# Cross-attention and a block-scaled feed-forward layer on one core: the root ahead of the mask, four exponent buffers, outputs gathered at each pass's end

## The chip, the cores and the metric

The kernel runs on one core of a Trainium2 chip. The metric is device microseconds of one execution, the median of three runs. Names of engines in the profile: PE does matmuls (PEld is its weight load), DVE is the vector engine, ACT the scalar engine, POOL is GpSimd, SP issues most DMAs. Each engine has its own in-order program; semaphores tie them together.

## The reference

Four batches of 256 tokens with 512 features, in float32, go through a cross-attention with a residual and a feed-forward layer with a residual:

```python
x = x + xattn(layernorm(x), ctx, ctx, mask)     # 32 heads of 16, 8 key/value groups, 64 context rows
x = x + ffn(layernorm(x), w1, w3, w2)           # 512 -> 1792 -> 512
# xattn: softmax(q k^T / 4 + mask) v, mask of 256 x 64 shared by batches and heads
# ffn:   y = (silu(x w1^T) * (x w3^T)) w2^T; each 128 x 128 block of a weight has its own scale
```

The activations are scaled and scaled back by blocks, which leaves them as they are up to rounding.

## The kernel before, in words

**Passes, steps, slots.** Each batch is one pass of the feed-forward layer, four in all. A pass has 14 steps, one for each 128 of the 1792 hidden features, 56 steps in all. A step `n` on PE (lines 541 to 551) is a gate product, an up product (`hidden_half`, 12 matmuls each) and the output product of step `n - 2` (`output_step`, 12 matmuls, `LAG = 2`). Every float32 operand is split into a rounded part (`_hi`) and a rest (`_lo`), and a product is the sum hi hi, hi lo, lo hi. Between the products stand places called slots: `3n`, `3n + 1`, `3n + 2`. The attention of the next batch is cut into pieces and put into these slots by tables that were written out by hand (`OCTET_AT`, `NORM_AT` and what is derived from them, lines 97 to 106). All engines follow the same tables, each in its own order.

**One step through the engines.** The gate product goes to ACT (`th`, a tanh, L864), then DVE (`tg`, `gate`, L694); the up product to DVE (`h`, `hidden`, L702), then ACT (`h_hi`, L873) and POOL (`h_lo`, `low_hidden`, L998). There is one PSUM bank for the gate and one for the up product, so the next gate product waits for `tg` and the next up product for `h`.

**Attention in slots.** A batch has four groups of eight heads, called octets here (`q`). An octet at slot `at` has its scores on PE at `at` (L467, L471), the maxima on DVE at `at + 1` (L664 to L670), a transpose of the maxima (L676) and a subtraction (L677) on DVE at `at + 2`, the exponent on ACT at `at + 4` (L803), sums and values on PE at `at + 5` (L483, L486), the weighing on DVE (L683 to L690) and the addition to the stream on POOL (L953). Within a slot's third DVE first does `gate` (third 1) or `hidden` (third 2), then the attention, then its share of the weights. `NORM_AT` places a normalisation: the slot where PE turns the stream, and the slot where PE turns it back; in between come DVE's statistics (L608, L610), POOL's roots (`roots_of`, L938 to L943) and DVE's scaling (L630). After the turn back ACT takes the high part (L798) and DVE the low part (L636).

**Weights.** In the first pass each weight tile is loaded by SP, scaled by ACT (L836), rounded by ACT (L843) or DVE (L717), and the rest is made by POOL (L966). A tile of one kind (gate, up, output) in one step is called a piece. Nine pieces are made before the steps begin (`early`, L982, L983 on POOL). Nine steps' tiles stay in a ring, and the passes run through the chunks to and fro, so later passes load less.

**Start.** The first batch's attention runs ahead of step 0, in two halves of 128 tokens. PE computes the scores once with tokens along the partitions, to find the maxima (`token_masks`, `token_scores`; DVE L643), and once with context rows along them (`half_masks`, `half_scores`, `half_shift`). The mask is brought in by a matmul with a selection matrix. `half_exponent` on ACT has three buffers for four exponents. Filler matmuls (`warm`, L338) stand where PE would idle.

Of the kernel before, what the change touches and what calls it, by code (L numbers as in the profile page):

```python
# [13 lines left out]
P = 128  # L14
# [6 lines left out]
TILE = 128  # L21
# [11 lines left out]
ATTS = 4  # L33

# [62 lines left out]
OCTET_AT = {OCTS * b + o: [5, SLOTS + 1, 2 * SLOTS + 1][b - 1] + 7 * o for b in range(1, B) for o in range(OCTS)}  # L97

MASKED = [q for q in OCTET_AT if q >= 2 * OCTS and q % OCTS]
SCORE = {at: q for q, at in OCTET_AT.items()}  # L100
WEIGHT = {at + 4: q for q, at in OCTET_AT.items()}
VALUE = {at + 5: q for q, at in OCTET_AT.items()}
NORM_AT = {(1, 0): (None, 4), (1, 1): (34, 38), (2, 0): (35, 41), (2, 1): (SLOTS + 30, SLOTS + 35),
# [9 lines left out]
def build(nc, xq, xr, kd, vd, mask, sel, scales, w1, w3, w2, out):  # L113
    with ExitStack() as ctx:
# [35 lines left out]
        tops = sb("tops", [P, 2, 4, 4, 8])  # L150

        mask_sums = tops[:, :, :, :, :].rearrange("p j r k z -> p (j r k z)")
        e = sb("e", [P, 3, 4, S])
# [7 lines left out]
        att = sb("att", [P, ATTS, S])  # L161
# [35 lines left out]
        sums_done = sem("sums_done")  # L197
        mask_done = sem("mask_done")
# [43 lines left out]
        def half_exp(j, i):  # L242

            return FOURS[j][:, :, i * S:(i + 1) * S], e[:, (2 * j + i) % 3, :, :]
# [5 lines left out]
        def t_bank(b, which, j, turned=False):  # L250

            if b == 0:
                return f_ps[:, 2 + j, :]
            if (b, which) == (1, 0) and turned:
                return f_ps[:, j, :]
            return s_ps[:, 2 + j, :] if which == 0 else s_ps[:, j, :]
# [77 lines left out]
        def _(pe):  # L334
# [51 lines left out]

            def half_scores(j):


                banks = FOURS[j]  # L390
                at = slice(j * TILE, (j + 1) * TILE)
                if j == 0:

                    pe.wait_ge(top_max, 1)
                    half_masks(j, 0)
                    half_masks(j, 1)
                pe.wait_ge(top_max, 2 + j)
                pe.transpose(banks[:, 3, 0:P], tops[:, j, :, :, :].rearrange("p r k z -> p (r k z)"), ident[:, :]).then_inc(top_turned, 1)
                for r in range(2 - 2 * j, 4):
                    if r == 3:  # L400
                        pe.wait_ge(rows_done, j + 1)
                    half_masks(j, r)
                for o in range(OCTS):
                    for r in range(4):
                        last = pe.matmul(banks[:, r, o * TILE:(o + 1) * TILE], keys(0, o, r), xn[32 * r:32 * r + 32, o, at],
                                         start=False, stop=False, skip_group_check=True)
                last.then_inc(s_done, 2)
# [35 lines left out]
            def sum_turn_input(j):  # L443

                for o in range(OCTS):
                    last = pe.matmul(t_bank(0, 1, j)[:, o * P:(o + 1) * P], xs[:, o, tokens(0, j)], ident[:, :],
                                     start=(o == 0), stop=False, skip_group_check=True)
                last.then_inc(xs_read, 1)

            def sum_turn_attention(j):  # L450
                pe.wait_ge(a_done, 2 * j + 2)
                for o in range(OCTS):
                    last = pe.matmul(t_bank(0, 1, j)[:, o * P:(o + 1) * P], att[:, o, j * TILE:(j + 1) * TILE], ident[:, :],
                                     start=False, stop=(o == OCTS - 1), skip_group_check=True)
                last.then_inc(x_turned, 1)
# [19 lines left out]
            def values(q):  # L475
                b, o = divmod(q, OCTS)
                if o == 0:
                    pe.wait_ge(in_v[b], 16 * 4)
                pe.wait_ge(e_done, q + 1)
                dst = s_ps[:, 3, :]  # L480

                for r in range(4):
                    pe.matmul(dst[32 * r:32 * r + 32, S:2 * S], ones_p[:, :, :].rearrange("p w d -> p (w d)"),  # L483
                              e[:, q % 3, r, :], start=True, stop=True)
                for r in range(4):
                    last = pe.matmul(dst[32 * r:32 * r + 32, 0:S], vp[:, b, o, :], e[:, q % 3, r, :], start=True, stop=True)  # L486
                last.then_inc(v_done, 1)
# [12 lines left out]
            def hidden_half(n, kind):  # L500
                b, k = n // CHUNKS, LOAD_OF[n]
                ring = LOADS[k][1]
                if kind == 0 and n % CHUNKS == 0:
                    pe.wait_ge(xn_hi_done, 2 * (b + 1))
                    pe.wait_ge(xn_lo_done, 2 * (b + 1))
                if n == 0:
                    pe.wait_ge(a_done, OCTS)
                if k >= AHEAD:
                    pe.wait_ge(w_hi_done[kind], k + 1 - AHEAD)
                pe.wait_ge(w_lo_done[kind], k + 1)  # L510
                if n > 0:
                    pe.wait_ge([tg_done, h_done][kind], n)
                dst = [g_ps, u_ps][kind][:, 0:S]
                for o in range(OCTS):
                    pe.matmul(dst, w_hi[:, ring, kind, o, :], xn_hi[:, b % 2, o, :], start=(o == 0), stop=False)  # L515
                    pe.matmul(dst, w_lo[:, ring, kind, o, :], xn_hi[:, b % 2, o, :], start=False, stop=False)  # L516
                    last = pe.matmul(dst, w_hi[:, ring, kind, o, :], xn_lo[:, b % 2, o, :], start=False, stop=(o == OCTS - 1))  # L517
                last.then_inc([g_done, u_done][kind], 1)
# [22 lines left out]
            def step(n):  # L541
                hidden_half(n, 0)
                if n < STEPS - CHUNKS:
                    attention(3 * n)
                hidden_half(n, 1)
                if n < STEPS - CHUNKS:
                    attention(3 * n + 1)
                if n >= LAG:
                    output_step(n - LAG)
                if n < STEPS - CHUNKS:  # L550
                    attention(3 * n + 2)
# [10 lines left out]
            token_masks(1, [f_ps[:, r, :] for r in range(2)])  # L562
# [5 lines left out]
            token_masks(1, [f_ps[:, r, :] for r in range(2, 4)])  # L568
            token_scores(1)
            half_scores(0)  # L570
            half_shift(0)
# [22 lines left out]
        def _(dve):  # L594
# [76 lines left out]

            def subtract(q):

                shifted = e[:, q % 3, :, :]
                dve.wait_ge(v_done, q - 2)
                link(dve.transpose(shifted.rearrange("p x (a c) -> p (x a) c", c=32), maxs[:, :].unsqueeze(2).broadcast_to([P, 32, 32])))  # L676
                dve.tensor_tensor(shifted, s_ps[:, :, 0:S], shifted, ALU.subtract).then_inc(m_done, 1)  # L677
# [48 lines left out]
            def attention(slot):  # L726
# [4 lines left out]
                if slot - 2 in SCORE:  # L731
                    subtract(SCORE[slot - 2])
# [33 lines left out]
            token_maxima(1)  # L766
            for m in ROUNDED_EARLY:
                early_round(m)
# [16 lines left out]
        def _(act):  # L785
# [15 lines left out]
            def exponent(q):  # L801
                act.wait_ge(m_done, q - OCTS + 1)
                act.activation(e[:, q % 3, :, :], e[:, q % 3, :, :], ACT.Exp, scale=SCALE).then_inc(e_done, 1)  # L803

            def half_exponent(j, i):
                act.wait_ge(sh_done, 2 * j + 2)
                if (j, i) == (1, 1):
                    act.wait_ge(v_done, 1)
# [11 lines left out]
            def masks_of(q):  # L820

                act.wait_ge(m_done, q - OCTS)
                act.activation(s_ps[:, 0:3, 0:S], mask_sums.unsqueeze(1).broadcast_to([P, 3, S]), ACT.Copy).then_inc(masks_in, 1)

            def last_mask_of(q):

                act.wait_ge(a_done, q)
                act.activation(s_ps[:, 3, 0:S], mask_sums, ACT.Copy).then_inc(masks_in, 1)
# [30 lines left out]

            def step(n):  # L860
                for third in range(3):
# [9 lines left out]
                    if third == 0 and n > 0:  # L871
                        act.wait_ge(h_done, n)
                        act.activation(h_hi[:, (n - 1) % H_BUFS, :], h[:, (n - 1) % 2, :], ACT.Copy).then_inc(h_hi_done, 1)  # L873
# [16 lines left out]
            first_half(0, 1)  # L890
            act.wait_ge(in_scl, 16)
# [4 lines left out]
            act.activation(mask_sums, mask_raw[:, :], ACT.Copy, scale=1.0 / SCALE).then_inc(mask_scaled, 1)  # L896
            act.wait_ge(mask_scaled, 1)
# [9 lines left out]
            act.wait_ge(h_done, STEPS)  # L907
            act.activation(h_hi[:, (STEPS - 1) % H_BUFS, :], h[:, (STEPS - 1) % 2, :], ACT.Copy).then_inc(h_hi_done, 1)

        @block.gpsimd  # L910
        def _(pool):
# [89 lines left out]
            def step(n):  # L1001
                for third in range(3):
                    if third == 1 and n > 0:
                        low_hidden(n - 1)
                    if n < STEPS - CHUNKS:
# [17 lines left out]
            pool.wait_ge(sel_done, 1)  # L1023
            pool.wait_ge(const_act, 1)
            pool.tensor_tensor(mask_split[T:P, :], mask_raw[T:P, :], mask_split[T:P, :].bitcast(F32), ALU.subtract).then_inc(mask_done, 1)
            pool.wait_ge(mask_done, 1)
            for k in range(2):
                root_of(k)
            pool.wait_ge(in_scl, 16)
            pool.tensor_scalar(scl[:, :, 2, :], scl[:, :, 2, :], 0.5, None, ALU.mult).then_inc(scl_done, 1)  # L1030
            for m in range(7):
                early(m)
            root_of(2)
            root_of(3)
            early(7)
            early(8)
# [3 lines left out]
            low_hidden(STEPS - 1)  # L1040
# [57 lines left out]
```

## Time and profile before

| | |
|---|---|
| three runs | 327.55, 328.07, 328.49 us, median 328.07 |
| the profiled execution | 328.14 us, of which 326.1 are the span from first to last instruction |
| granted TensorE clock | 1.000 |
| busy: PE, DVE, ACT, POOL | 312.1, 196.9, 191.5, 183.2 us |
| means: `th`, `tg`, `h`, `h_hi`, `h_lo` | 0.38, 0.42, 0.42, 0.41, 0.74 us |
| means: exponent of an octet, `maxima`' first part | 1.06, 1.25 us |
| means: scaling a piece (4 x 0.39, overlapped), rest of a piece on POOL | 1.27, 1.29 us |
| POOL's six instructions for a root pair | 2.2 us (101.04 to 103.24) |

Busy time of PE is from modelled ends of matmuls that overlap, so the interval from start to start says more than the length of one. A row of a timeline has the start in us from the span's beginning, the length in us, engine, line, operation, output and inputs, count, and in brackets the idle time just before it with what ended it.

### The profile page before, as it was taken

How to read it: one execution, taken by the hardware profiler on the slowest of the kernel's cores; microseconds unless marked ns; L12 is line 12 of the kernel's file. 1: busy time of each engine (PE TensorE's matmuls, PEld its weight loads, DVE VectorE, ACT ScalarE, POOL GpSimd, SP SyncE). 2: the span in 40 equal slices, each digit the busy share in tenths (PEclk: the TensorE clock that was granted, in tenths of full speed). 3: DMA queues.
4: the chain of work that ended last, by engine and by line, in shares of the span. 5: the costliest groups of instructions: out<-in, count | busy, mean ns of one | idle time of the engine just before them, and what ended most of it. 6: DMA issues, size and time to landing. Idle time of an engine off the chain costs nothing.

```text
span 326.1 us, 7455 instructions
## 1 busy us (share of the span) xinstructions
PE 312.1 (96%) x2807; PEld 285.9 (88%) x2807; DVE 196.9 (60%) x397; ACT 191.5 (59%) x533; POOL 183.2 (56%) x226
## 2 busy tenths in 40 slices
PE   7899888999999799999999999999999999999995
PEld 3577777988889798998999998998999999999995
DVE  3648768876969456767866556867865232332232
ACT  2585798888796225658664415657665215666630
POOL 3576897596967611455548611455558413556640
PEclk9999999999999999999999999999999999999999
DMA  5827264657442301122131301122132202233002
GB/s 135 277 37 227 65 168 111 176 159 193 142 139 73 123 2 64 34 88 65 45 97 41 123 2 64 34 77 60 63 96 80 83 2 98 73 89 96 2 0 66
DMA packets 30674, 29.14 MB, mean 89 GB/s; under 512 B 12976, under 2 KB 19504, under 8 KB 30640
## 3 DMA queue, kind: packets, MB, share of 16 engines
q1 hardware_dynamic: 29552, 28.54, 30.0%
q8 instruction: 23, 0.38, 0.5%
q10 hardware_dynamic: 1088, 0.13, 0.3%
q14 instruction: 11, 0.09, 0.1%
HBM read 26.56 MB, written 2.10 MB: 88 GB/s over the span
## 4 chain that ended last, share of the span: by engine, by line
PE 76%; DVE 12%; ACT 6%; issue 3%; DMA 1%; POOL 1%; SPq 1%; DVEq 0%; POOLq 0%; ACTq 0%
PE f_ps L515 14%; PE f_ps L516 13%; PE f_ps L517 13%; PE f_ps L534 7%; PE f_ps L535 7%; PE f_ps L536 7%; ACT w_raw L836 3%; PE s_ps L471 2%; PE s_ps L483 2%; DVE max L664 2%; DVE e L676 2%; PE s_ps L486 1%; PE s_ps L350 1%; PE s_ps L359 1%; DMA e<-mask_dram 1%
## 5 line engine op out<-in xcount | busy, mean ns | idle before, releaser
L515 PE MATMUL f_ps<-xn_hi,w_hi 128*128 128x256 f32 x448 | 128.8, 287 | 4.2 <-issue 2.6
L516 PE MATMUL f_ps<-xn_hi,w_lo 128*128 128x256 f32 x448 | 126.5, 282 | 0.0
L517 PE MATMUL f_ps<-xn_lo,w_hi 128*128 128x256 f32 x448 | 126.5, 282 | 0.0
L966 POOL TENSOR_TENSOR w_lo<-w_raw,w_hi 128x512 fp32r<-128x512 f32 x78 | 100.3, 1292 | 35.6 <-DVE w_hi L717 35.5
L836 ACT ACTIVATE w_raw<-w_raw,scl 128x128 f32<-128x128 f32 x344 | 107.2, 390 | 1.4 <-DMA w_raw<-w_dram 1.4
L515 PEld LDWEIGHTS f_ps<-xn_hi,w_hi 128*128 128x128 f32 x448 | 84.8, 189 | 11.5 <-issue 10.5
L516 PEld LDWEIGHTS f_ps<-xn_hi,w_lo 128*128 128x128 f32 x448 | 84.3, 188 | 0.0
L517 PEld LDWEIGHTS f_ps<-xn_lo,w_hi 128*128 128x128 f32 x448 | 84.1, 188 | 0.0
L998 POOL TENSOR_TENSOR h_lo<-h,h_hi 128x256 fp32r<-128x256 f32 x56 | 41.3, 737 | 66.6 <-ACT h_hi L873 64.3
L694 DVE SCALAR_TENSOR_TENSOR tg<-th,f_ps 128x256 f32<-128x256 f32 x56 | 23.5, 419 | 73.9 <-ACT th L864 73.9
L534 PE MATMUL f_ps<-h_hi,w_hi 128*128 128x256 f32 x224 | 64.2, 287 | 0.0
L535 PE MATMUL f_ps<-h_lo,w_hi 128*128 128x256 f32 x224 | 63.3, 283 | 0.0
L536 PE MATMUL f_ps<-h_hi,w_lo 128*128 128x256 f32 x224 | 63.2, 282 | 0.0
L864 ACT ACTIVATE th<-f_ps 128x256 f32<-128x256 f32 x56 | 21.2, 379 | 56.0 <-PE f_ps L517 55.9
L534 PEld LDWEIGHTS f_ps<-h_hi,w_hi 128*128 128x128 f32 x224 | 42.7, 191 | 3.3 <-issue 3.3
L536 PEld LDWEIGHTS f_ps<-h_hi,w_lo 128*128 128x128 f32 x224 | 42.8, 191 | 0.0
L535 PEld LDWEIGHTS f_ps<-h_lo,w_hi 128*128 128x128 f32 x224 | 42.7, 191 | 0.0
L717 DVE TENSOR_REDUCE w_hi<-w_raw 128x512 fp32r<-128x512 f32 x52 | 35.3, 679 | 3.3 <-ACT w_raw L836 3.0
L873 ACT ACTIVATE h_hi<-h 128x256 fp32r<-128x256 f32 x55 | 22.5, 408 | 18.0 <-DVE h L702 18.0
L702 DVE TENSOR_TENSOR h<-tg,f_ps 128x256 f32<-128x256 f32 x56 | 23.4, 418 | 13.1 <-PE f_ps L517 11.9
L803 ACT ACTIVATE e<-e 128x1024 f32<-128x1024 f32 x12 | 12.7, 1060 | 15.8 <-DVE e L677 15.8
L664 DVE TRANSPOSE_TENSOR_REDUCE max<-s_ps 128x32 f32<-128x1024 f32 x12 | 15.0, 1249 | 7.9 <-PE s_ps L471 7.6
(129 smaller groups left out, 313.4 us busy)
## 6 DMA issues: line engine op xcount, KB each, us to landing
w_raw<-w_dram SPq DMA_DIRECT2D x87, 256.0 KB, 2.7
xs<-xr_dram SPq DMA_DIRECT2D x8, 256.0 KB, 4.1
out_dram<-xs SPq DMA_DIRECT2D x8, 256.0 KB, 2.2
kt<-kd_dram SPq DMA_DIRECT2D x28, 32.0 KB, 2.6
vp<-vd_dram SPq DMA_DIRECT2D x16, 16.0 KB, 2.5
e<-sel_dram SPq DMA_DIRECT2D x2, 64.0 KB, 2.7
kt<-kd_dram ACTq DMA_DIRECT2D x4, 32.0 KB, 3.1
e<-mask_dram SPq DMA_DIRECT2D x1, 128.0 KB, 3.9
```

The lines of the kernel that those rows point to most:

```text
L515: pe.matmul(dst, w_hi[:, ring, kind, o, :], xn_hi[:, b % 2, o, :], start=(o == 0), stop=False)
L516: pe.matmul(dst, w_lo[:, ring, kind, o, :], xn_hi[:, b % 2, o, :], start=False, stop=False)
L517: last = pe.matmul(dst, w_hi[:, ring, kind, o, :], xn_lo[:, b % 2, o, :], start=False, stop=(o == OCTS - 1))
L534: pe.matmul(y, w_hi[:, ring, 2, o, :], hi, start=fresh, stop=False, skip_group_check=True)
L535: pe.matmul(y, w_hi[:, ring, 2, o, :], lo, start=False, stop=False, skip_group_check=True)
L536: last = pe.matmul(y, w_lo[:, ring, 2, o, :], hi, start=False, stop=(n % CHUNKS == CHUNKS - 1), skip_group_check=True)
L694: dve.scalar_tensor_tensor(out=tg[:, :], in0=th[:, :], scalar=1.0, in1=g_ps[:, 0:S], op0=ALU.add, op1=ALU.mult).then_inc(tg_done, 1)
L702: dve.tensor_tensor(h[:, n % 2, :], tg[:, :], u_ps[:, 0:S], ALU.mult).then_inc(h_done, 1)
L717: dve.tensor_reduce(w_hi[:, slot, kind, :, :], w_raw[:, kind, k % RAW, :, :].unsqueeze(3), AX.X, ALU.max).then_inc(w_hi_done[kind], 1)
L836: act.activation(raw[:, o, :], raw[:, o, :], ACT.Copy, scale=scl[:, LOADS[k][0], kind, o:o + 1]).then_inc(wd_done[kind], 1)
L966: pool.tensor_tensor(w_lo[:, slot, kind, :, :], w_raw[:, kind, k % RAW, :, :], w_hi[:, slot, kind, :, :].bitcast(F32), ALU.subtract).then_ ...
L998: pool.tensor_tensor(h_lo[:, n % H_BUFS, :], h[:, n % 2, :], h_hi[:, n % H_BUFS, :].bitcast(F32), ALU.subtract).then_inc(h_lo_done, 1)
```

## The change

- POOL: `root_of(0)` stands ahead of the mask's low part; in the start the order of `early` and `root_of(2)`, `root_of(3)` changes from seven pieces ahead of the roots to six.
- PE: all four mask products of the second token half come after the first token scores; the transposes of the maxima get a function of their own (`half_rows`), and half 1's is issued ahead of half 0's shift. Two of half 1's four mask products become one DVE instruction (`masks_half`) that fills the banks.
- `e` has four buffers (`EXPS`), the fourth exponent's wait for `v_done` is gone, `mask_sums` has a tile of its own.
- The turn back of batch 0 goes to banks of `s_ps`, and a pass's first gate product does its four low-token matmuls last, with the wait for `xn_lo` in front of them only.
- Batch 1's octets move by one slot (5 to 6), the turns of (1, 1) and (2, 0) by one and the turn back of (1, 1) from 38 to 40; the transpose (`SPREAD`) and the subtraction (`SUBTRACT`) get tables of their own: where `at + 2` is a step's second third, the subtraction comes a slot later.
- Outputs: the first two steps of a pass have none; the last step of a pass has three.

```diff
-OCTET_AT = {OCTS * b + o: [5, SLOTS + 1, 2 * SLOTS + 1][b - 1] + 7 * o for b in range(1, B) for o in range(OCTS)}
+OCTET_AT = {OCTS * b + o: [6, SLOTS + 1, 2 * SLOTS + 1][b - 1] + 7 * o for b in range(1, B) for o in range(OCTS)}
+SPREAD = {at + 2: q for q, at in OCTET_AT.items()}
+SUBTRACT = {at + 2 + ((at + 2) % 3 == 1): q for q, at in OCTET_AT.items()}
-NORM_AT = {(1, 0): (None, 4), (1, 1): (34, 38), (2, 0): (35, 41), (2, 1): (SLOTS + 30, SLOTS + 35),
+NORM_AT = {(1, 0): (None, 4), (1, 1): (35, 40), (2, 0): (36, 41), (2, 1): (SLOTS + 30, SLOTS + 35),
...
+            def half_rows(j):
+                if j == 0:
+                    pe.wait_ge(top_max, 1)
+                    half_masks(0, 0)
+                    half_masks(0, 1)
+                pe.wait_ge(top_max, 2 + j)
+                pe.transpose(FOURS[j][:, 3, 0:P], tops[:, j, :, :, :].rearrange("p r k z -> p (r k z)"), ident[:, :]).then_inc(top_turned, 1)
+
             def half_scores(j):
...
+                half_masks(j, 2)
+                pe.wait_ge(rows_done, j + 1)
+                half_masks(j, 3)
+                if j == 1:
+                    pe.wait_ge(masks_half, 1)
...
             def hidden_half(n, kind):
...
-                if kind == 0 and n % CHUNKS == 0:
+                first = kind == 0 and n % CHUNKS == 0
+                if first:
                     pe.wait_ge(xn_hi_done, 2 * (b + 1))
-                    pe.wait_ge(xn_lo_done, 2 * (b + 1))
...
-                    last = pe.matmul(dst, w_hi[:, ring, kind, o, :], xn_lo[:, b % 2, o, :], start=False, stop=(o == OCTS - 1))
+                    if not first:
+                        last = pe.matmul(dst, w_hi[:, ring, kind, o, :], xn_lo[:, b % 2, o, :], start=False, stop=(o == OCTS - 1))
+                if first:
+                    pe.wait_ge(xn_lo_done, 2 * (b + 1))
+                    for o in range(OCTS):
+                        last = pe.matmul(dst, w_hi[:, ring, kind, o, :], xn_lo[:, b % 2, o, :], start=False, stop=(o == OCTS - 1))
...
                 hidden_half(n, 1)
                 if n < STEPS - CHUNKS:
                     attention(3 * n + 1)
-                if n >= LAG:
+                if n % CHUNKS >= LAG:
                     output_step(n - LAG)
+                if n % CHUNKS == CHUNKS - 1 and n < STEPS - 1:
+                    for m in range(n - LAG + 1, n + 1):
+                        output_step(m)
...
-            token_masks(1, [f_ps[:, r, :] for r in range(2)])
...
-            token_masks(1, [f_ps[:, r, :] for r in range(2, 4)])
+            token_masks(1, [f_ps[:, r, :] for r in range(4)])
             token_scores(1)
+            half_rows(0)
             half_scores(0)
+            half_rows(1)
             half_shift(0)
             half_scores(1)
...
+            def spread(q):
+                shifted = e[:, q % EXPS, :, :]
+                dve.wait_ge(v_done, q - EXPS + 1)
+                link(dve.transpose(shifted.rearrange("p x (a c) -> p (x a) c", c=32), maxs[:, :].unsqueeze(2).broadcast_to([P, 32, 32])))
...
-                if slot - 2 in SCORE:
-                    subtract(SCORE[slot - 2])
+                if slot in SPREAD:
+                    spread(SPREAD[slot])
+                if slot in SUBTRACT:
+                    subtract(SUBTRACT[slot])
...
+            dve.wait_ge(mask_scaled, 1)
+            dve.wait_ge(top_max, 3)
+            dve.tensor_scalar(f_ps[:, 0:2, :].rearrange("p r (o t) -> p (r o) t", o=OCTS),
+                              mask_sums[:, TILE:2 * TILE].unsqueeze(1).broadcast_to([P, 2 * OCTS, TILE]), 1.0, None,
+                              ALU.mult).then_inc(masks_half, 1)
...
-                if (j, i) == (1, 1):
-                    act.wait_ge(v_done, 1)
...
-                    if third == 0 and n > 0:
-                        act.wait_ge(h_done, n)
-                        act.activation(h_hi[:, (n - 1) % H_BUFS, :], h[:, (n - 1) % 2, :], ACT.Copy).then_inc(h_hi_done, 1)
+                    if third == 0 and n % CHUNKS:
+                        high_hidden(n - 1)
+                    if third == 2 and n % CHUNKS == CHUNKS - 1:
+                        high_hidden(n)
...
+            root_of(0)
+            pool.wait_ge(ln_root, 1)
             pool.wait_ge(const_act, 1)
             pool.tensor_tensor(mask_split[T:P, :], mask_raw[T:P, :], mask_split[T:P, :].bitcast(F32), ALU.subtract).then_inc(mask_done, 1)
             pool.wait_ge(mask_done, 1)
-            for k in range(2):
-                root_of(k)
+            root_of(1)
...
-            for m in range(7):
+            for m in range(6):
                 early(m)
             root_of(2)
             root_of(3)
-            early(7)
-            early(8)
+            for m in range(6, EARLY):
+                early(m)
             roots_of(1, 0)
```

`high_hidden(n)` is the two lines that it replaces, for step `n`; POOL's `low_hidden` moves with it.

## Rows read from the trace of the kernel before

**Rows 1.** The page: busy time of the engines, and the chain that ended last by engine.

```profile
PE 312.1 (96%) x2807; PEld 285.9 (88%) x2807; DVE 196.9 (60%) x397; ACT 191.5 (59%) x533; POOL 183.2 (56%) x226
...
PE 76%; DVE 12%; ACT 6%; issue 3%; DMA 1%; POOL 1%; SPq 1%; DVEq 0%; POOLq 0%; ACTq 0%
```

**Rows 2.** Waits of PE: line, releaser, us in total, times, longest.

```profile
PE f_ps L515 <- issue: 2.6, 3, 1.7
...
PE f_ps L515 <- DVE h L702: 1.4, 2, 1.0
...
PE s_ps L483 <- ACT e L803: 0.5, 2, 0.2
```

**Rows 3.** Timelines of PE and POOL, the first 9 us.

```profile
1.42 3.17 PE L338 MATMUL s_ps<-h 128*128 128x512 bf16 x7 [1.42 <-POOL max L1012]
...
7.05 0.72 POOL L1025 TENSOR_TENSOR mask_split<-e,mask_split 64x256 fp32r<-64x256 f32 x1 [3.33 <-ACT mask_split L885]
...
8.38 0.58 POOL L927 TENSOR_TENSOR root<-ve,nhalf 128x1 f32<-128x1 f32 x1
```

**Rows 4.** Timelines of DVE and PE, 15 to 20 us.

```profile
15.24 2.28 DVE L643 TENSOR_REDUCE tops<-f_ps 128x32 f32<-128x2048 f32 x1
...
18.59 1.18 PE L383 MATMUL f_ps<-mask_split,sel_p 128*128 128x512 f32 x4
```

**Rows 5.** Timelines of ACT, PE, DVE and POOL, 23 to 38 us.

```profile
23.32 1.02 ACT L810 ACTIVATE e<-f_ps 128x1024 f32<-128x1024 f32 x1 [0.47 <-PE s_ps L439]
...
33.91 1.03 PE L338 MATMUL s_ps<-h 128*128 128x512 bf16 x4
35.53 0.36 PE L515 MATMUL f_ps<-xn_hi,w_hi 128*128 128x256 f32 x1 [0.59 <-issue]
...
34.74 0.69 DVE L636 TENSOR_TENSOR xn_lo<-f_ps,xn_hi 128x512 fp32r<-128x512 f32 x1 [0.30 <-ACT xn_hi L798]
...
34.31 0.62 POOL L982 CAST w_hi<-w_raw 128x512 fp32r<-128x512 f32 x1
...
37.14 0.24 POOL L938 TENSOR_SCALAR ve<-mv 128x2 f32<-128x2 f32 x1 [0.85 <-DVE mv L610]
```

**Rows 6.** Timelines of DVE and PE, 39 to 52 us.

```profile
39.63 1.52 DVE L630 TENSOR_SCALAR x_tok<-f_ps,mv,rstd 128x512 f32<-128x512 f32 x2
...
41.66 0.41 DVE L694 SCALAR_TENSOR_TENSOR tg<-th,f_ps 128x256 f32<-128x256 f32 x1
...
51.18 0.41 DVE L702 TENSOR_TENSOR h<-tg,f_ps 128x256 f32<-128x256 f32 x1
...
43.41 0.74 PE L467 MATMUL s_ps<-mask_split,sel_p 128*128 128x256 f32 x4 [1.00 <-ACT xn L791]
...
51.73 0.36 PE L515 MATMUL f_ps<-xn_hi,w_hi 128*128 128x256 f32 x1 [0.99 <-DVE h L702]
```

**Rows 7.** ACT and PE timelines, then a window: length, busy by engine, clock, DMA.

```profile
90.38 1.06 ACT L803 ACTIVATE e<-e 128x1024 f32<-128x1024 f32 x1 [2.69 <-DVE e L677]
...
108.09 0.36 PE L515 MATMUL f_ps<-xn_hi,w_hi 128*128 128x256 f32 x1 [1.73 <-issue]
...
100.00:112.00 12.00, 10.01 (x83) 9.62 (x82) 8.83 (x19) 4.59 (x14) 9.95 (x19) 1.00 0.31 97
```

**Rows 8.** Timelines of PE and DVE, 117 to 124 us.

```profile
117.93 0.39 PE L534 MATMUL f_ps<-h_hi,w_hi 128*128 128x256 f32 x1
...
119.47 0.28 PE L515 MATMUL f_ps<-xn_hi,w_hi 128*128 128x256 f32 x1
...
120.91 0.28 PE L515 MATMUL f_ps<-xn_hi,w_hi 128*128 128x256 f32 x1
...
118.07 1.25 DVE L664 TRANSPOSE_TENSOR_REDUCE max<-s_ps 128x32 f32<-128x1024 f32 x1 [0.73 <-PE s_ps L471]
...
121.73 1.23 DVE L677 TENSOR_TENSOR e<-s_ps,e 128x1024 f32<-128x1024 f32 x1
122.87 0.41 DVE L694 SCALAR_TENSOR_TENSOR tg<-th,f_ps 128x256 f32<-128x256 f32 x1
```

More of the change, by code:

```diff
@@ L33 @@
 ATTS = 4
+EXPS = 4
 def chunk_of(n):
@@ L148, in build @@
         maxs = sb("maxs", [P, 32])
-        tops = sb("tops", [P, 2, 4, 4, 8])
-        mask_sums = tops[:, :, :, :, :].rearrange("p j r k z -> p (j r k z)")
-        e = sb("e", [P, 3, 4, S])
+        att = sb("att", [P, ATTS, S])
+        tops = att[:, 3, :].rearrange("p (j r k z) -> p j r k z", j=2, r=4, k=4)
+        mask_sums = sb("mask_sums", [P, S])
+        e = sb("e", [P, EXPS, 4, S])
         mask_raw = e[:, 1, 0, :]
@@ L160, in build @@
         rows = sb("rows", [P, S])
-        att = sb("att", [P, ATTS, S])
         scl = sb("scl", [P, CHUNKS, 3, OCTS])
@@ L197, in build @@
         sums_done = sem("sums_done")
+        masks_half = sem("masks_half")
         mask_done = sem("mask_done")
@@ L242, in half_exp @@
         def half_exp(j, i):
-            return FOURS[j][:, :, i * S:(i + 1) * S], e[:, (2 * j + i) % 3, :, :]
+            return FOURS[j][:, :, i * S:(i + 1) * S], e[:, 2 * j + i, :, :]
         def half_out(j):
@@ L252, in t_bank @@
             if b == 0:
-                return f_ps[:, 2 + j, :]
+                return f_ps[:, 2 + j, :] if turned or which == 0 else s_ps[:, 2 + j, :]
             if (b, which) == (1, 0) and turned:
@@ L391, in half_scores @@
                 at = slice(j * TILE, (j + 1) * TILE)
[L392 to L402, printed above, removed]
+                half_masks(j, 2)
[3 more added lines that the diff above has]
+                    pe.wait_ge(masks_half, 1)
                 for o in range(OCTS):
@@ L445, in sum_turn_input @@
                 for o in range(OCTS):
-                    last = pe.matmul(t_bank(0, 1, j)[:, o * P:(o + 1) * P], xs[:, o, tokens(0, j)], ident[:, :],
+                    last = pe.matmul(t_bank(0, 1, j, True)[:, o * P:(o + 1) * P], xs[:, o, tokens(0, j)], ident[:, :],
                                      start=(o == 0), stop=False, skip_group_check=True)
@@ L452, in sum_turn_attention @@
                 for o in range(OCTS):
-                    last = pe.matmul(t_bank(0, 1, j)[:, o * P:(o + 1) * P], att[:, o, j * TILE:(j + 1) * TILE], ident[:, :],
+                    last = pe.matmul(t_bank(0, 1, j, True)[:, o * P:(o + 1) * P], att[:, o, j * TILE:(j + 1) * TILE], ident[:, :],
                                      start=False, stop=(o == OCTS - 1), skip_group_check=True)
@@ L483, in values @@
                     pe.matmul(dst[32 * r:32 * r + 32, S:2 * S], ones_p[:, :, :].rearrange("p w d -> p (w d)"),
-                              e[:, q % 3, r, :], start=True, stop=True)
+                              e[:, q % EXPS, r, :], start=True, stop=True)
                 for r in range(4):
-                    last = pe.matmul(dst[32 * r:32 * r + 32, 0:S], vp[:, b, o, :], e[:, q % 3, r, :], start=True, stop=True)
+                    last = pe.matmul(dst[32 * r:32 * r + 32, 0:S], vp[:, b, o, :], e[:, q % EXPS, r, :], start=True, stop=True)
                 last.then_inc(v_done, 1)
@@ L670, in maxima @@
                 link(dve.tensor_reduce(maxs[:, :], max2[:, :, :].rearrange("p k x -> p x k"), AX.X, ALU.max))
+            def spread(q):
+                shifted = e[:, q % EXPS, :, :]
+                dve.wait_ge(v_done, q - EXPS + 1)
+                link(dve.transpose(shifted.rearrange("p x (a c) -> p (x a) c", c=32), maxs[:, :].unsqueeze(2).broadcast_to([P, 32, 32])))
             def subtract(q):
-                shifted = e[:, q % 3, :, :]
-                dve.wait_ge(v_done, q - 2)
-                link(dve.transpose(shifted.rearrange("p x (a c) -> p (x a) c", c=32), maxs[:, :].unsqueeze(2).broadcast_to([P, 32, 32])))
+                shifted = e[:, q % EXPS, :, :]
                 dve.tensor_tensor(shifted, s_ps[:, :, 0:S], shifted, ALU.subtract).then_inc(m_done, 1)
@@ L802, in exponent @@
                 act.wait_ge(m_done, q - OCTS + 1)
-                act.activation(e[:, q % 3, :, :], e[:, q % 3, :, :], ACT.Exp, scale=SCALE).then_inc(e_done, 1)
+                act.activation(e[:, q % EXPS, :, :], e[:, q % EXPS, :, :], ACT.Exp, scale=SCALE).then_inc(e_done, 1)
             def half_exponent(j, i):
                 act.wait_ge(sh_done, 2 * j + 2)
-                if (j, i) == (1, 1):
-                    act.wait_ge(v_done, 1)
                 src, dst = half_exp(j, i)
@@ L822, in masks_of @@
                 act.wait_ge(m_done, q - OCTS)
-                act.activation(s_ps[:, 0:3, 0:S], mask_sums.unsqueeze(1).broadcast_to([P, 3, S]), ACT.Copy).then_inc(masks_in, 1)
+                act.activation(s_ps[:, 0:3, 0:S], mask_sums[:, :].unsqueeze(1).broadcast_to([P, 3, S]), ACT.Copy).then_inc(masks_in, 1)
             def last_mask_of(q):
                 act.wait_ge(a_done, q)
-                act.activation(s_ps[:, 3, 0:S], mask_sums, ACT.Copy).then_inc(masks_in, 1)
+                act.activation(s_ps[:, 3, 0:S], mask_sums[:, :], ACT.Copy).then_inc(masks_in, 1)
             def dequantise(k, kind):
@@ L858, in attention, with high_hidden @@
                     last_mask_of(SCORE[slot])
+            def high_hidden(n):
+                act.wait_ge(h_done, n + 1)
+                act.activation(h_hi[:, n % H_BUFS, :], h[:, n % 2, :], ACT.Copy).then_inc(h_hi_done, 1)
             def step(n):
@@ L890, in _ @@
             first_half(0, 1)
+            act.activation(mask_sums[:, :], mask_raw[:, :], ACT.Copy, scale=1.0 / SCALE).then_inc(mask_scaled, 1)
             act.wait_ge(in_scl, 16)
@@ L895, in _ @@
             maximum_rows(1)
-            act.activation(mask_sums, mask_raw[:, :], ACT.Copy, scale=1.0 / SCALE).then_inc(mask_scaled, 1)
-            act.wait_ge(mask_scaled, 1)
             half_exponent(0, 0)
@@ L906, in _ @@
                 step(n)
-            act.wait_ge(h_done, STEPS)
-            act.activation(h_hi[:, (STEPS - 1) % H_BUFS, :], h[:, (STEPS - 1) % 2, :], ACT.Copy).then_inc(h_hi_done, 1)
         @block.gpsimd
@@ L1002, in step @@
                 for third in range(3):
-                    if third == 1 and n > 0:
+                    if third == 1 and n % CHUNKS:
                         low_hidden(n - 1)
+                    if third == 2 and n % CHUNKS == CHUNKS - 1:
+                        low_hidden(n)
                     if n < STEPS - CHUNKS:
@@ L1039, in _ @@
                 step(n)
-            low_hidden(STEPS - 1)
 def kernel(x, ctx_1024, mask_SxS2_ff0, L0_ffn_w1, L0_ffn_w1_scale, L0_ffn_w3, L0_ffn_w3_scale,
```

## The prediction

> **What bounds the kernel now.** I read the page first: PE is busy 312.1 of 326.1 us, and the chain that ended last is 76% PE [rows 1]. So the time is PE's work, which this change only reorders (two of its mask products go to DVE), plus the places where PE stands still. Then I read the waits of PE, which name those places [rows 2], and the timelines around each. Up to 35.53 us runs the first batch's attention, one long chain through all engines. In the first of the four passes PE then stands still 1.00 for `xn` at 43.41 [rows 6], 1.4 in two places for `h`, the longer 0.99 at 51.73, and 2.0 in two places of "issue", 1.73 of it at 108.09 [rows 7]. (The third "issue", 0.59, is that before 35.53.) After the first pass it waits only twice, 0.5 together, for an exponent. The reader should see how little there is to win after 110 us: a wait that the change adds there counts in full.
>
> Of one step I call the gate product g, the up product u and the output product out, each 12 matmuls. One takes 1.44 start to start (119.47 to 120.91), and 1.54 behind another kind of matmul (117.93 to 119.47) [rows 8]. Steps count from 0; pass two begins with g(14).
>
> **The start, up to g(2).** Root 0 now goes ahead of the mask part on POOL, and root 1 behind it. Root 1 sets when the second half of `x_tok` comes, and with it the first token scores. It starts at 8.38 today; the mask part at 7.05 moves back by a root (to about 7.3), so root 1 starts at 8.1. Only 0.3 is won [rows 3], and it is spent at once: four mask products, not two, stand ahead of the second token scores, +0.5 on PE there (four took 1.18 [rows 4]). The transpose behind them comes as before.
> Half 1 gains: its transpose is issued before half 0's shift, and two of its four mask products (18.59, 1.18 for four) go to DVE, -0.6 for the scores behind them. No row shows a DVE fill of 1024 columns; the nearest are 1.23 for a subtraction of 1024 [rows 8] and 1.52 for scaling 2 x 512 [rows 6], so between 0.6 (half the former) and 1.6; I take the former. It starts after the last token maximum (15.24 + 2.28, less 0.3: 17.2) and its reader comes at 19.1, so it costs nothing at either end: DVE is idle there. Past 19.1 each 0.1 would be paid. The two roundings that it pushes back by 1.2 go on to POOL, which waits for ACT a little later in the start anyway [rows 4].
> ACT's fourth exponent waited 0.47 for PE's values and started at 23.32. With a buffer of its own it follows the third, which moves by 0.6: 22.2. What hangs on it (sums, `att`, statistics, root 3, `x_tok`) moves by 1.1, and DVE, whose own part moves by 0.6 but had 0.6 to spare before the last product with `att`, just keeps up. g(0) at 35.53 waited for the low part (34.74 + 0.69 = 35.43). With eight of its matmuls ahead of the low part it waits for the filler matmuls only (33.91 + 1.03 = 34.94, less 1.1): 33.85, -1.7 [rows 5].
> But POOL now has three early pieces behind root 3 and not two. Each takes 1.9 (a rounding of 0.62, as at 34.31, then 1.28), so they end at 31.3 + 5.75 = 37.05, and batch 1's roots start where they start today, 37.14 [rows 5]. So `x_tok` of batch 1 (39.63 today, behind a rounding that is then done) gains 0.3, the gate behind it (41.66 + 0.41) 0.2, and g(2) starts at 41.9. Today the same work is done at 43.41, where the scores begin that will come behind g(2), which hides the wait for `xn`. **Start: -1.5**; without POOL's queue it would be 1.0 more [rows 6].
>
> **The rest of pass one.** u(3) waited until 51.73 because DVE ran transpose and subtraction of octet 4 before `h` (51.18 + 0.41) [rows 6]. With the octet a slot later, `h` comes first. Next late is the exponent: ACT has two pieces ahead of `th`, the maxima stand behind the gate that needs `th`, and so the subtraction ends near 51.4, the exponent (1.06) at 52.5, while PE comes to the values at 52.05. Of 1.16 (0.99 and two hand-overs) 0.6 is won, between 0 and 1.16. The second wait for `h`, 0.4: the split of transpose and subtraction frees `h`, but the exponent lands where a piece and its rounding stand ahead of the next `th`; some 0.3 comes back. -0.1, from -0.6 to +0.5 [rows 2].
> At 108.09 PE waits for POOL, whose queue is then two root chains (2.2 each) and the pieces of step 13; POOL is busy 9.95 of 12 us there [rows 7]. In the new order a piece stands between the chains, so g(13) no longer waits, but u(13) does, for `h_lo`, a root chain and a piece more. I get one stall of 2.0 to 2.3 in place of 1.73 and 0.27: 0, from -2.0 (POOL's queue in time) to +1.0. **Rest of pass one: -0.7.**
>
> **The catch-up.** Three outputs at a pass's end are the same PE work. out(13) needs `h`, `h_hi` and `h_lo` (0.42, 0.41, 0.74 and some 0.3 of hand-over), which out(11) and out(12), 2.88, cover. But what stood in front of the moved outputs loses its cover. From 118.07, at the end of the first scores of batch 2, DVE has maxima, transpose and subtraction (121.73 + 1.23), and only then the gate of step 15 (122.87 + 0.41 = 123.28). g(16) needs that gate. Between scores and g(16) PE has out, g, u, out today; both outs go. g(15) starts at 117.93, u(15) at 119.47, and g(16) could at 120.91; it starts at the gate's end plus 0.14 (as 51.59 to 51.73), 123.42: **a stall of 2.51** [rows 6, 8]. The split does not help: slot 45 is a step's first third, where both parts stay ahead of the gate. There are two such places: batch 3 repeats these rows 73.58 us later (PE 191.51, gate end 196.86), 2.51 again, in step 30. Pass four has no attention; gate and `th`, 0.8 together, fit into u's 1.44. The tail is as before. **Catch-up: +5.0.**
>
> **Sum** against the profiled execution, 328.14 us for a span of 326.1 (the runs' median, 328.07, is 0.07 lower): -1.5 - 0.7 + 5.0 = +2.8, so 330.9. Its own range, with the gains between 1.0 and 3.9, is 329.2 to 332.2.
>
> **Rivals.**
> 1. Faster: POOL is early enough throughout pass one, and PE's waits there go altogether. Start -2.5, then 1.16, 0.6 and 2.3 more: 6.6 won, 5.0 lost, 326.5. It decides where more than 6.0 is won. For it: POOL is busy only 56% of the span [rows 1]. Against it: it is full just where it would have to be early [rows 7].
> 2. No change: only the end of pass one gets better. ACT waited 2.69 for octet 7's exponent at 90.38; that exponent now stands behind the next `th`, so ACT, and POOL behind it, could run 2 further ahead and the stall at u(13) goes. 4.5 won, 5.0 lost, 328.6. Against it: ACT's `h_hi` waits for `h`, which PE paces.
> 3. Slower still: the clock falls in the new stalls. In 100 to 112, with the stall of 1.73, the granted clock is 1.00 [rows 7]. But seven filler matmuls at the start took 3.17, 0.45 each [rows 3], against 1.03 for four later, 0.26 [rows 5]; a stretch like that loses 7 x 0.19 = 1.3, two of them 2.7: 333.6. No stall of 2.5 is in this trace. The Trainium skill, "TensorE: Matmul & The Clock Gate", section "HAM oscillation — how this bites in real kernels", speaks for it: gaps between bursts of matmuls put the engine back to half its clock, and the next burst starts slow. By that rule idle time in one piece is dearer than its length; the stall of 1.73 here does not bear it out.
>
> **Chances.** Forecast 0.71, rival 1 0.10, rival 2 0.14, rival 3 0.05. A measurement of this kernel can tell about 0.3%, 0.98 us, from no change. So faster 0.10, same 0.14, slower 0.76. From 328.2 to 333.4 leaves out rival 1 and the far ends of the others, under 2 in 10.
>
> **What would show it.** g(0) near 33.9 and g(2) near 41.9; u(3) without a wait; one wait near u(13); above all two new waits of PE for the gate (`tg`), some 2.4 each, in steps 16 and 30, behind DVE's subtraction. If these two are missing or short, the forecast is wrong. If they are there and the time is yet under 329, pass one gained more than I found, and the start of g(14) shows how much. A granted clock under 1.00 behind them is rival 3.

## The result, and the profile after

| | before | after |
|---|---|---|
| median of four runs | 327.87 us | 335.37 us (334.27 to 337.39) |
| ratio | | 1.0236, interval 1.0209 to 1.0263 |
| profiled execution, its span | 328.14, 326.1 us | 337.39, 335.6 us |
| mean granted clock | 1.000 (profiled execution) | 0.989, 0.995, 0.993, 0.995 (run by run, in the order 337.39, 334.27, 336.41, 334.33 us) |

The forecast was 330.9, with a range up to 333.4: the sign was right, the size not. The loss is 7.5 and not 2.8.

The page of the kernel after, engines' busy time and the clock in 40 slices:

```profile
PE 316.3 (94%) x2804; PEld 288.8 (86%) x2805; DVE 197.7 (59%) x398; ACT 191.4 (57%) x533; POOL 182.7 (54%) x226
...
PEclk9999999999999799999999997999999999999999
```

PE has nearly the same matmuls to do (2804 against 2807), but is busy 4.2 us longer, as part of them ran at a lower clock, and still its share of the span is less [rows 1]. The clock row, all nines before, has two slices with 7. Waits of PE of the kernel after (line, releaser, us in total, times, longest):

```profile
PE f_ps L525 <- DVE tg L719: 5.1, 3, 2.4
PE f_ps L525 <- issue: 2.5, 1, 2.5
...
PE s_ps L493 <- ACT e L835: 1.2, 4, 0.4
```

The waits for `h` are gone, those for an exponent have grown from 0.5 to 1.2 [rows 2], and a new releaser heads the list: `tg`. Of its three waits two are long; the third is 0.35, ahead of g(2). The three long waits of the kernel after one by one, from PE's timeline:

```profile
108.77 0.36 PE L525 MATMUL f_ps<-xn_hi,w_hi 128*128 128x256 f32 x1 [2.50 <-issue]
...
127.48 0.36 PE L525 MATMUL f_ps<-xn_hi,w_hi 128*128 128x256 f32 x1 [2.36 <-DVE tg L719]
...
203.61 0.36 PE L525 MATMUL f_ps<-xn_hi,w_hi 128*128 128x256 f32 x1 [2.35 <-DVE tg L719]
```

They are u(13), g(16) and g(30). DVE's timeline ahead of the second shows why, and answers to [rows 8]:

```profile
122.13 1.25 DVE L685 TRANSPOSE_TENSOR_REDUCE max<-s_ps 128x32 f32<-128x1024 f32 x1 [0.73 <-PE s_ps L481]
...
124.50 1.25 DVE L697 STREAM_TRANSPOSE e<-maxs 128x1024 f32<-128x1024 f32 x1
125.78 1.22 DVE L702 TENSOR_TENSOR e<-s_ps,e 128x1024 f32<-128x1024 f32 x1
126.92 0.41 DVE L719 SCALAR_TENSOR_TENSOR tg<-th,f_ps 128x256 f32<-128x256 f32 x1
```

The rows are those of before, 4.05 later (the first 4.06); the gate ends at 127.33, and PE follows 0.15 behind it. What is new is that PE, with no output products in between, has been idle since 125.1.

Now the windows of the kernel after (length, busy time of PE, PEld, DVE, ACT and POOL, granted clock, DMA share, GB/s), two behind u(13), one behind g(16), three behind g(30):

```profile
108.50:112.00 3.50, 3.23 (x18) 3.27 (x19) 0.00 (x0) 0.00 (x0) 2.09 (x3) 0.63 0.51 145
112.00:116.00 4.00, 4.00 (x32) 4.00 (x31) 3.15 (x5) 1.61 (x3) 0.74 (x1) 0.89 0.01 4
...
127.40:130.00 2.60, 2.52 (x28) 1.90 (x28) 2.02 (x4) 2.12 (x4) 0.73 (x1) 1.00 0.23 75
...
203.50:206.00 2.50, 2.39 (x20) 1.91 (x24) 1.77 (x4) 2.15 (x4) 0.66 (x1) 0.80 0.19 62
206.00:208.00 2.00, 2.00 (x16) 1.01 (x9) 0.91 (x3) 0.00 (x0) 0.07 (x1) 0.50 0.53 184
208.00:210.00 2.00, 2.00 (x17) 2.00 (x17) 1.36 (x4) 0.96 (x4) 0.74 (x1) 0.89 0.00 0
```

Behind two of the three waits, those for u(13) and g(30), the clock falls, from 206 to 208 to half, the level of 1.2 GHz; behind g(16) it stays at 1.00. Eight matmuls for the values took 1.08 there and 0.62 behind g(16). What is missing of full clock in the last three windows is 2.5 x 0.20 + 2.0 x 0.50 + 2.0 x 0.11 = 1.7 us; in the first two it is 3.5 x 0.37 + 4.0 x 0.11 = 1.7.

Where the time went, from PE's timelines, the same amount of PE's work done at both ends of each row:

| up to | before | after | difference |
|---|---|---|---|
| g(0) | 35.53 | 34.05 | -1.5 |
| g(2); before: the scores ahead of it | 43.41 | 42.49 | -0.9 |
| g(4) | 55.86 | 54.10 | -1.8 |
| out(10) | 103.90 | 103.22 | -0.7 |
| g(14); after: less 2.9 for out(12) and out(13) | 113.77 | 114.94 | +1.2 |
| g(17) | 130.02 | 133.78 | +3.8 |
| g(31) | 203.60 | 211.43 | +7.8 |
| last output product | 321.10 | 328.90 | +7.8 |
| end of the span | 326.1 | 335.6 | +9.5 |

The last 1.7 is a store that landed late in this one execution: from the start of the last output product to the end took 6.7, against 5.0 before and 5.0 or 5.1 in the profiles of the runs below, but for 6.4 in `k10_no_spread`. `k5_root_later` and `k4b_filler` end with the same code and took 5.0 and 5.1, so I count it as no part of the change; what made these stores late was not tried. The median seems to hold some of it. The runs of 334.27 and 334.33 have a mean clock of 0.995, which is 1.7 us missing in a span of 332.5, one fall; the run of 336.41 took 2.1 longer at nearly the same clock, which would fit a late store, though no profile of it is there. By this estimate about 1.0 of the median's 7.5 is such stores.

### The profile page after: what moved, and what is told of

It is laid out like the page before. It is cut to its first block and busy times, and to the rows that moved or that the text cites. A ratio compares the mean times of both kernels' runs of the same rounds, so it can differ in the third digit from the quotient of the medians.

```text
span 335.6 us, 7454 instructions
## 1 busy us (share of the span) xinstructions
PE 316.3 (94%) x2804; PEld 288.8 (86%) x2805; DVE 197.7 (59%) x398; ACT 191.4 (57%) x533; POOL 182.7 (54%) x226
## 5 line engine op out<-in xcount | busy, mean ns | idle before, releaser
L528 PE MATMUL f_ps<-xn_lo,w_hi 128*128 128x256 f32 x432 | 122.6, 284 | 0.0
L528 PEld LDWEIGHTS f_ps<-xn_lo,w_hi 128*128 128x128 f32 x432 | 81.7, 189 | 0.0
```

## Experiments

**The catch-up alone, and the change without it.** `k2_only_catchup` is the kernel before with the new order of outputs, `k1_no_catchup` the kernel after with the old one. The edit of the latter:

```diff
-                if n % CHUNKS >= LAG:
+                if n >= LAG:
                     output_step(n - LAG)
-                if n % CHUNKS == CHUNKS - 1 and n < STEPS - 1:
-                    for m in range(n - LAG + 1, n + 1):
-                        output_step(m)
```

(`high_hidden` and `low_hidden` move accordingly, left out here; `k2_only_catchup` has the reverse edit in the kernel before).

> The kernel before with the catch-up alone. Theory A: two new waits for tg of 2.4 us in steps 16 and 30, and none elsewhere: 327.9 + 5.0 = 332.9, and up to 3 us more where the clock falls behind them. Theory B: within 1 us of 327.9.

> The changed kernel with the outputs of every step two steps later throughout, as in the kernel before; all else as changed. Theory A (the catch-up uncovers the gate behind DVE's subtraction, and the clock falls in the long stalls): the two waits for tg in steps 16 and 30 go, 2.5 us each, and so does the slow clock behind step 30; the wait of 2.5 before u(13) stays. 329 to 330 us. Theory B (the moved octets and turns of pass one carry the loss): the time stays above 333.

Measured: 335.33 for the catch-up alone, ratio 1.0224 (1.0189 to 1.0258); 329.02 for the change without it (327.25 to 329.74, ten runs), ratio 1.0025. The medians of the catch-up alone and of the whole change are the same. PE's waits with it alone, two for `tg` and everything else as in [rows 2]:

```profile
PE f_ps L515 <- DVE tg L697: 4.7, 2, 2.4
```

Its profiled run has two falls of the clock, 1.7 each, behind g(16) and g(30); 336.18 less 3.4 is 332.8, 4.9 above the 327.92 of the kernel before beside it. Theory B falls: the moved octets and turns of pass one do not carry the loss. In `k1_no_catchup` the wait of 2.52 before u(13) is left, and its ten runs show what a fall of the clock costs: three with a mean clock of 1.000 took 327.25, 327.27 and 327.52, seven with 0.994 or 0.995 took 328.88 to 329.74. The medians of the two groups, 327.27 and 329.10, differ by 1.8, one fall. It comes in some runs of the same kernel and not in others: the profiled run had the wait of 2.52, and a clock of 1.00 behind it.

**Is it DVE's chain that the gate waits for?** `k10_no_spread` leaves out one link, the transpose of the maxima, for the first octets of batches 2 and 3:

```diff
-                if slot in SPREAD:
+                if slot in SPREAD and SPREAD[slot] not in (2 * OCTS, 3 * OCTS):
                     spread(SPREAD[slot])
```

(the subtraction gets the transpose's wait for `v_done`, left out here).

> The changed kernel without DVE's transpose of the maxima (1.24 us) for the first octet of batches 2 and 3; the subtraction then takes what the buffer holds. Theory A (the gate stands behind DVE's chain): the two waits for tg shrink by the transpose, from 2.36 to 1.1 each, and no fall of the clock follows them; the wait before u(13) stays, with its fall in some runs: 330.5 to 332. Theory F (the gate is late for another reason, ACT or the product itself): the waits keep 2 us or more, above 333.5.

Measured 333.05 (330.72 to 333.45). The time misses what was expected: three of the four runs have a mean clock of 0.995, in the profiled one with the fall behind u(13) and, at its end, a store that was 1.3 late; the one with 1.000 took 330.72. The waits do not miss. PE's timeline:

```profile
126.24 0.36 PE L525 MATMUL f_ps<-xn_hi,w_hi 128*128 128x256 f32 x1 [1.08 <-DVE tg L720]
```

1.28 less than 2.36, for 1.25 taken out and one hand-over; the same at g(30). So PE's wait follows DVE's chain one for one. Nor was ACT late: in the kernel after the `th` that this gate reads ended at 124.12, while DVE came to the gate at 126.92. Theory F falls.

**Does idle time of PE make the clock fall?** `k4_filler` and `k4b_filler` put 20 matmuls that add zeros (`fill`, its definition left out here) into the three waits:

```diff
+                if n in (CHUNKS + LAG, 2 * CHUNKS + LAG):
+                    fill(20)
                 hidden_half(n, 0)
...
+                if n == CHUNKS - 1:
+                    fill(20)
                 hidden_half(n, 1)
```

> The changed kernel with 20 filler matmuls of 256 columns (zeros added to the output bank, about 2.2 us) in each of the three long stalls: before u(13), g(16) and g(30). Theory A (idle PE makes the clock fall): the stalls keep their length but the granted clock stays 1.00; 332.5 to 333.5 us, and the runs agree within 0.5 us. Theory C (the slow stretches come from something else): the clock still falls, and the time is that of the changed kernel, 334 to 337.

Measured 338.34. The zeros were written by POOL behind the early weight pieces, and PE had to wait for them before step 0, so this kernel moved a long wait to another place and took none away. It tells something all the same; its waits and its clock row:

```profile
PE f_ps L528 <- POOL naught L1086: 3.5, 1, 3.5
...
PEclk9999799999999999999999999999999999999999
```

In this profiled run the fall came behind the new wait, and none behind the three that were filled. (The other three runs have a mean clock of 0.990 and not 0.993; that would be one more fall, and no profile says where.) With the zeros written at the start:

> The changed kernel with 20 filler matmuls of 256 columns (zeros added to the output bank, some 2.2 us) in each of the three long stalls, their zeros written at the kernel's start so that nothing waits for them. Theory A (idle PE makes the clock fall): next products start when they did, the granted clock is 1.00 throughout, 332.5 to 333.5 us, and the runs agree within 0.6 us. Theory C (the slow stretches have another cause): the clock still falls behind the stalls; 334 to 337.

Measured 333.29 (333.11 to 333.52), ratio 1.0163; mean clocks 0.999 to 1.000. Its timeline and windows at g(16) and behind u(13):

```profile
124.17 2.36 PE L562 MATMUL f_ps<-naught 128*128 128x256 bf16 x20
126.68 0.36 PE L528 MATMUL f_ps<-xn_hi,w_hi 128*128 128x256 f32 x1 [0.16 <-DVE tg L732]
...
109.20:113.00 3.80, 3.79 (x32) 3.80 (x33) 1.54 (x3) 1.09 (x2) 1.84 (x2) 1.00 0.42 138
```

The stalls are as long as before, 2.5 from 124.17 to 126.68, only filled; the clock stays; and the scatter of 3 us shrinks to 0.4. Theory C falls. Against the kernel before as measured beside it, 328.06, this is 5.2 more with the clock at 1.00; 0.5 of that is its own later start (g(0) at 34.53, not 34.05), so 4.7 is waiting. Of the 7.5 that leaves 2.8: one fall of 1.7, and about 1.0, the late stores of the estimate above.

**The wait before u(13).** `k5_root_later` moves one turn by a slot, so that POOL makes the piece for u(13) before the second root chain (part of a line):

```diff
-(2, 0): (36, 41)
+(2, 0): (37, 41)
```

> The changed kernel with the turn of batch 2's first normalisation one slot later (37, not 36), so that POOL makes the weight piece for u(13) before the second root chain. Theory A (POOL's queue makes the wait before u(13)): that wait, 2.5 us, goes and the slow clock behind it too: 331 to 332.5 us. Theory D (the pieces are late anyway): a wait of 1.5 us or more stays there, above 334.

Measured 333.64 (332.65 to 335.12). The wait shrinks to 0.28 as theory A says, but the time is 1.1 above the range: the waits for `tg` are still there, and the clock fell behind both in the profiled run (means 0.988 to 0.995). Less one wait is not less one fall. Both remedies together, the old order of outputs and the turn at 37:

> The changed kernel without the catch-up and with the turn of batch 2's first normalisation at 37. Theory A: both costs go and nothing takes their place, no wait of PE over 1 us after 34 us, clock 1.00 in every run: 325.5 to 326.5 us. Theory D (the low part of pass two's first product or POOL is late at the pass's end): a wait of 1 us or more before g(14), 327.5 or more.

Measured 325.57 (325.48 to 325.70), ratio 0.9927 (0.9915 to 0.9939): faster than both kernels, with a clock of 1.000 or 0.999 in each run. Theory D falls: no wait of 1 us or more before g(14) takes their place.

**The start.** `k7_start_only` takes the start's edits alone; `k9_seven_ahead` is `k6_nocatch_root` with seven early pieces ahead of the second pair of roots:

```diff
-            for m in range(6):
+            for m in range(7):
                 early(m)
             root_of(2)
             root_of(3)
-            for m in range(6, EARLY):
+            for m in range(7, EARLY):
                 early(m)
```

> The kernel before with the edits of the start alone (root first, masks on DVE, fourth buffer, low part last, six pieces ahead of the roots): octets, turns and outputs at their old places. Theory A (POOL's three pieces behind root 3 hold up batch 1's roots): g(0) near 34.0, 1.5 earlier, but x_tok of batch 1 no earlier than before: 327.3 to 328.3. Theory E (the start's gain lasts): 326.2 to 326.8.

Measured 327.51, ratio 0.9989 (0.9980 to 0.9998), g(0) at 33.86. The roots of batch 1 start later than the 37.14 of [rows 5], and `x_tok` follows them; timelines of POOL and DVE:

```profile
37.40 0.24 POOL L966 TENSOR_SCALAR ve<-mv 128x2 f32<-128x2 f32 x1
...
39.70 1.53 DVE L648 TENSOR_SCALAR x_tok<-f_ps,mv,rstd 128x512 f32<-128x512 f32 x2 [1.65 <-issue]
```

39.70, where it was 39.63 [rows 6]: g(0) is 1.7 earlier, and `x_tok` of batch 1 no earlier at all. PE, which came to the turn of its first half only at 41.37 before, now waits for it and turns at 40.56, so g(2) starts at 43.93 and not 44.72: of the 1.7 there is 0.8 left. Then the order of the pieces:

> As k6_nocatch_root, with seven early pieces ahead of the second pair of roots, as in the kernel before, not six. Theory A (POOL's third piece behind root 3 costs the start 1 us): batch 1's roots start at 36.2, not 37.6, g(2) about 1.2 earlier; 1.0 us faster than k6_nocatch_root: 324.5 to 325.5. Theory E (POOL's order there does not matter): within 0.3 us of k6_nocatch_root.

Measured 324.93 (324.43 to 326.15), ratio 0.9914 (0.9899 to 0.9929). Roots of batch 1 at 36.63, now with a wait of 0.84 for DVE's statistics ahead of them, g(2) at 41.53 and not 42.72. One of its six runs, the one of 326.15, has a mean clock of 0.996, though its profile has no wait of PE over 0.5 between g(0) and the end; why is open. The last output product starts 0.9 earlier than in `k6_nocatch_root`, and the medians differ by 0.6: theory A, somewhat smaller.

**The octets' slots.**

> As k9_seven_ahead, but batch 1's octets at slot 5, where they were before, and the turns of (1, 1) at 34 and 38; batch 2's first turn stays at 37, and the split of transpose and subtraction stays. Theory A (moving the octets wins the waits for xn and h, 1.0 and 0.6, and gives 1.2 back later in the pass): about even, 324.5 to 326. Theory G (the move is worth the waits it removes): 326 to 327.5.

Measured 324.88 (324.86 to 325.24), even with `k9_seven_ahead`: theory A. The wait for `xn` (0.98) is back, the exponent in step 3 is waited for 0.55 and not 0.40, and g(4) starts at 53.93 and not 53.42; but from g(4) to u(12) PE needs 45.7 and not 46.8. The wait for `h` is not back, as the split of transpose and subtraction stays. What the moved octets, with the turns behind them, win in steps 2 and 3 they give back by step 12.

## Why the prediction was wrong

- **The catch-up, +5.0: right.** Two waits for `tg` of 2.4, in steps 16 and 30, behind DVE's subtraction; PE's loss per place is 3.95 - 1.44 = 2.51 start to start, 2.51 forecast for each.
- **The clock, rival 3 at a chance of 0.05: the first step that failed.** I took the 1.73 of before, with a clock of 1.00, as evidence for 2.5. The runs show a fall of 1.7 each behind some waits of 2.35 to 2.52 and not behind others: two in the profiled run and, by their mean clocks, one in each of the others. The rule that I cited from the Trainium skill ("TensorE: Matmul & The Clock Gate", "HAM oscillation — how this bites in real kernels"), that gaps between bursts put the engine back to half clock, fits what was found, 0.50 from 206 to 208, and 1.00 with the gaps filled; not each gap did it, as g(16) with 1.00 shows. It deserved more than 0.05 for waits nearly half as long again as the longest before. Its price, 1.3 a fall, measured 1.7, and the rows that gave it were misread: the granted clock from 0 to 5 us is 1.00, so the seven slow filler matmuls there show no fall of it; what made them slow is open.
- **Pass one, -2.2: the second step that failed; it measured -0.3.** In parts. Start, -1.5 forecast, -0.9 found: g(0) came at 34.05 and not 33.85, and POOL's three pieces ended at 37.5 and not 37.05. They took 5.8, as forecast; but the end of root 3's chain ahead of them moved by 0.7, to 31.7, and not by the 1.1 that I had put down. Step 3, 0.6 to win: 0.8 found. Then steps 4 to 12, -0.1 forecast: +1.1, outside the bounds of -0.6 to +0.5. PE's timeline lists three waits there, 0.21 as before and the two below, for an exponent and for the stream on POOL; before, there was one of 0.40 for `h` beside the 0.21. That is 0.3 of the 1.1; where the rest goes is open. `k11_old_octets` shows that the loss comes with the moved octets and turns. End of pass one, 0 forecast: +0.3. In `k1_no_catchup`, whose clock stayed, out(10) to out(11) takes 7.90 and not 7.64; in the profiled execution of the kernel after a fall of the clock comes on top.

```profile
92.54 0.64 PE L493 MATMUL s_ps<-e,ones_p 128*32 128x256 f32 x8 [0.31 <-ACT e L835]
...
98.53 1.09 PE L356 MATMUL s_ps<-ident,xs 128*128 128x128 f32 x8 [0.42 <-POOL xs L985]
```

- **The fill on DVE, taken at 1.23 where no row showed one: right.** It took 1.23 and ended at 18.54; the scores that read it began at 19.45, so it cost nothing, as forecast. From DVE's timeline of the kernel after:

```profile
17.31 1.23 DVE L796 TENSOR_SCALAR f_ps<-mask_sums 128x1024 f32<-128x1024 f32 x1
```

- **That one stall near u(13) replaces two: right**, though it is 2.50 and not 2.0 to 2.3.
- Sum without the clock: +5.0 - 0.3 = +4.7, the 4.7 that `k4b_filler` gives. The forecast's +2.8 lacks 1.9 for pass one and 1.7 for a fall of the clock; about 1.0 more in the median, late stores by the estimate above, is in no term of it.

## What to carry to other kernels

Work that stands between two dependent steps of the busiest engine is cover for the other engines' queues; gathering it elsewhere costs what it covered, and the place to look is the in-order queue of the engine that answers, here DVE with 4.8 us of attention ahead of a 0.4 us gate. A stall that is longer than any in the trace is to be priced with a fall of the clock and with scatter. A chain that is shortened pays only up to the next queue that it meets: of the start's 1.7 only 0.8 got past three pieces on POOL, and giving one back its old place was worth 0.6.

## What was not expected of the hardware

- One fall of the granted clock to the 1.2 GHz level costs 1.7 us here. The profiles of the kernel after, `k2_only_catchup`, `k4_filler`, `k5_root_later` and `k10_no_spread` hold eight falls, and in each 1.7 of full clock is missing; the two groups of `k1_no_catchup` differ by 1.8. It is not the same from run to run: seven of ten runs of `k1_no_catchup`, with its one wait of 2.52, have the mean clock of one fall.
- In `k2_only_catchup` and `k5_root_later`, where no long wait of this kind stands before u(13), the clock fell behind g(16); in the kernel after, where it had fallen behind u(13), it did not. Whether the one keeps off the other was not tried.
- Matmuls that only add zeros, in a place where PE would wait anyway, kept the clock at 1.00, brought the median from 335.37 to 333.29 and the scatter from 3 us to 0.4. Taking the waits away (`k6_nocatch_root`) gave 325.57.
- What sets whether a given wait is followed by a fall was not tried.
